# Edge counts built once, in the first pass, and kept in SBUF as bytes

## The edit

Pass 0 now also builds the counts of 75 of the 85 groups. A group's tiles are taken as two pairs and a single one, with windows of 20, 20 and 12 nodes. For each, VectorE makes the one-hots, TensorE multiplies them into one PSUM bank, and ScalarE copies the bank to bytes in `adjacency`. The hidden layer has one PSUM bank in place of two. The counts of a group are made one step after its messages: first pair, hidden layer, the message sum of the group before, second pair, edge weights, single tile.

Passes 1 and 2 widen these bytes to bf16, four pieces of a unit on ScalarE and one on VectorE, and multiply the rows by them; VectorE adds three windows a group. The last ten groups are gathered by GpSimd in one batch, with one-hots that VectorE makes; their sums stand after unit 12 of 15. VectorE splits h into its three parts, in place of GpSimd. The self interaction stands before pass 0, and the turn of h for layer 1 after the sums of pass 1.

```diff
-COUNTED, POOLED = (0, 1, 3), (2, 4)
+QS = (((0, 1), 0, 20), ((2, 3), 20, 20), ((4,), 40, 12))
+UNITS = 15
+KEPT = UNITS * UNIT
+BATCH = GROUPS - KEPT
+        adjacency = sb("adjacency", [128, KEPT, BLOCKS * CW], U8)
...
@@ TensorE, pass 0
+                def count(group, q):
+                    i, n, s, use, r, lap, a, kept, second, third, full = group
+                    tiles, off, w = QS[q]
+                    pe.wait_ge(edges_hot, a * NQ + (q + 1))
+                    if q or second:
+                        pe.wait_ge(counts_kept, a * NQ + q)
+                    for t in tiles:
+                        last = nc.tensor.matmul(counts_ps[:, 0:BLOCKS * w], row_hot[s][:, t, :],
+                                                column_hot[s][:, t, 0:BLOCKS * w], start=(t == tiles[0]),
+                                                stop=(t == tiles[-1]))
+                    last.then_inc(counted, 1)
...
                     def ahead(group):
+                        counting = group(-1) is not None and group(-1).kept
+                        if counting:
+                            count(group(-1), 0)
                         if group(2) is not None:
                             hidden(group(2))
+                        if group(-1) is not None:
+                            window(group(-1))
+                        if counting:
+                            count(group(-1), 1)
                         if group(1) is not None:
                             weights(group(1))
-                        window(group(0))
+                        if counting:
+                            count(group(-1), 2)
...
@@ ScalarE, pass 0
+            def keep_counts(group, q):
+                i, n, s, use, r, lap, a, kept, _, third, full = group
+                tiles, off, w = QS[q]
+                act.wait_ge(counted, a * NQ + (q + 1))
+                nc.scalar.copy(adjacency[:, bass.ds(i, 1), :].rearrange("p g (b w) -> p (g b) w", w=CW)[:, :, off:off + w],
+                               counts_ps[:, 0:BLOCKS * w].rearrange("p (b w) -> p b w", w=w)
+                               ).then_inc(counts_kept, 1)
...
@@ VectorE, pass 0
+            def edge_hots(group, q):
...
+                for t in tiles:
+                    vec.tensor_scalar(row_hot[s][:, t, :], columns[:TILE, 0:128],
+                                      src_p[:, bass.ds(i * GROUP + t, 1)], None, ALU.is_equal)
+                    last = vec.tensor_scalar(column_hot[s][:, t, 0:BLOCKS * w], columns[:TILE, 0:BLOCKS * w],
+                                             key_of[:, bass.ds(i * GROUP + t, 1)], None, ALU.is_equal)
+                last.then_inc(edges_hot, 1)
...
                 products(group(0))
+                edge_hots(group(0), 0)
+                sum_products(group(0))
+                edge_hots(group(0), 1)
                 if group(1) is not None:
                     factor_d(group(1))
-                sum_products(group(0))
+                edge_hots(group(0), 2)
...
@@ passes 1 and 2, TensorE
+                    def apply(u, c, again, ph=ph):
...
+                        for p in range(PIECES):
...
+                            for b in range(PIECE):
+                                last = nc.tensor.matmul(applied_ps[c], parts[:, p * PIECE + b, :],
+                                                        piece[p][0:TILE, :, b * CW:(b + 1) * CW],
+                                                        start=(p == 0 and b == 0),
+                                                        stop=(p == PIECES - 1 and b == PIECE - 1))
+                            last.then_inc(applied[ph - 1], 1)
...
@@ passes 1 and 2, VectorE
+                    def add_windows(windows, rows, row, g0, sem_of, before, after=None, ph=ph):
+                        for g in range(UNIT):
+                            _, at = nc.values_load_multi_w_load_instructions(
+                                row[0:1, bass.ds((g0 + g) * NQ, NQ)], engines=(mybir.EngineType.DVE,), min_val=0,
+                                max_val=NODES)
+                            for q, (tiles, off, w) in enumerate(QS):
+                                m = g * NQ + q
+                                if after is not None and m == 0:
+                                    dve.wait_ge(*after)
+                                elif before is not None or m:
+                                    dve.wait_ge(sem_of[ph - 1], (0 if before is None else before) + m)
+                                to = acc[0:rows, bass.ds(at[q], w)]
+                                vec.tensor_tensor(to, to, windows[0:rows, g, off:off + w], ALU.add
+                                                  ).then_inc(sem_of[ph - 1], 1)
...
+                    def unit(u, c, again, ph=ph, widen=widen, add_windows=add_windows):
+                        known = isinstance(u, int)
+                        if not (known and u == UNITS - 1):
+                            widen(u + 1, True)
+                        dve.wait_ge(applied[ph - 1], u * PIECES + PIECES)
...
```

More of the change, by code:

```diff
@@ L40 @@
 LAPS = [len(range(r, GROUPS, RING)) for r in range(RING)]
-Group = namedtuple("Group", "i n s use r lap second third full")
-UNIT = 5
-COUNTED, POOLED = (0, 1, 3), (2, 4)
[L48 to L52, removed]
+Group = namedtuple("Group", "i n s use r lap a kept second third full")
+QS = (((0, 1), 0, 20), ((2, 3), 20, 20), ((4,), 40, 12))
+NQ = len(QS)
+CW = sum(w for _, _, w in QS)
+MOST_W, LEAST_W = max(w for _, _, w in QS), min(w for _, _, w in QS)
+COUNTS = BLOCKS * MOST_W
+TABLE = 64
+MOST_PASSES = TABLE - 1
+UNIT = 5
+UNITS = 15
+KEPT = UNITS * UNIT
+PIECES = 5
+PIECE = BLOCKS // PIECES
+BANKS = 3
+BEFORE = 12
+BATCH = GROUPS - KEPT
+BATCH_TILES = BATCH * GROUP
+BATCHES = -(-GROUPS // BATCH)
+FRONT = BATCHES * BATCH - GROUPS
+HALVES = BATCH // UNIT
+ADDS = UNIT * NQ
 TURNED = 5
@@ new lines, in gnn, with sb_first @@
+        with ExitStack() as first:
+            def sb_first(name, shape, dt=F32):
+                return first.enter_context(nc.sbuf_tensor(name, shape, dt))
+            column_hot = [sb_first(f"column_hot{s}", [TILE, GROUP, COUNTS], BF16) for s in range(2)]
+            row_hot = [sb_first(f"row_hot{s}", [TILE, GROUP, 128], BF16) for s in range(2)]
+            prod = sb_first("prod", [TILE, GROUP, PATHS, MUL, MUL])
+            dprod = sb_first("dprod", [TILE, GROUP, 3, MUL])
+            z_v = [sb_first(f"z_v{s}", [TILE, GROUP, 3 * MUL]) for s in range(2)]
+            z_d = [sb_first(f"z_d{s}", [TILE, GROUP, MUL]) for s in range(2)]
+            distance = [sb_first(f"distance{s}", [TILE, GROUP, WINDOW]) for s in range(2)]
+            hot = [sb_first(f"hot{r}", [TILE, GROUP, WINDOW]) for r in range(RING)]
+            msg = [sb_first(f"msg{s}", [TILE, GROUP, ROWS]) for s in range(2)]
+            hid = [sb_first(f"hid{s}", [128, WIDTH]) for s in range(2)]
+            ef = [sb_first(f"ef{s}", [128, WIDTH]) for s in range(2)]
+            gath = [sb_first(f"gath{r}", [128, GROUP, FEAT]) for r in range(RING)]
+            src_slot = [sb_first(f"src_slot{r}", [128, GROUP], U32) for r in range(RING)]
+            columns = sb_first("columns", [128, COUNTS], I16)
+            w1 = sb_first("w1", [128, 2 * HID0])
+            b1 = sb_first("b1", [2 * HID0, 1])
+            w2_raw = sb_first("w2_raw", [128, WCOLS])
+            b2_raw = sb_first("b2_raw", [1, WCOLS])
+            w2 = sb_first("w2", [128, WCOLS])
+            bias_left = sb_first("bias_left", [1, WCOLS])
+            bias_parts = sb_first("bias_parts", [1, PARTS, WCOLS], BF16)
+            bias_rows = sb_first("bias_rows", [128, WCOLS], BF16)
+            bias_ones = sb_first("bias_ones", [128, TILE], BF16)
+            dst_raw = sb_first("dst_raw", [TILE, TILES], I32)
+            dst_rel = sb_first("dst_rel", [TILE, TILES])
+            src_f = sb_first("src_f", [TILE, TILES])
+            src_p = sb_first("src_p", [TILE, TILES])
+            src_b = sb_first("src_b", [TILE, TILES])
+            key = sb_first("key", [TILE, GROUPS, GROUP])
+            sh_all = sb_first("sh_all", [TILE, TILES, 4])
+            shc_all = sb_first("shc_all", [TILE, TILES, 3])
@@ L133, in gnn @@
+        piece = [sb(f"piece{p}", [128, UNIT, PIECE * CW], BF16) for p in range(PIECES)]
+        parts = sb("parts", [TILE, BLOCKS, 128], BF16)
+        batch_src = sb("batch_src", [128, BATCH_TILES], U32)
+        batch_rows = sb("batch_rows", [128, BATCH, GROUP, FEAT])
+        batch_hot = sb("batch_hot", [TILE, BATCH, GROUP, MOST_W])
+        inv_deg = sb("inv_deg", [ROWS, NODES])
+        h1_t = sb("h1_t", [HID1, NODES])
         xc = sb("xc", [TILE, BLOCKS, FEAT])
         sq = sb("sq", [TILE, BLOCKS, FEAT])
-        h = sb("h", [TILE, BLOCKS, FEAT])
@@ L176, in gnn @@
         ROW_ORDER = [[2, 0, 3, 1, 4], [1, 3, 2, 4, 0]]
[L177 to L183, removed]
+        hid_ps = psum[:, 5, 0:WIDTH]
+        window_ps = psum[0:ROWS, 6, 0:WINDOW]
+        counts_ps = psum[:, 7, :]
```

(194 more changed lines are left out.)

639 lines of the change are left out of this document (272 added, 367 removed).

## What the kernel has to compute

```
h = relu(layernorm(x))                                # 3125 nodes x 32
# tensor product, 53125 edges sorted by dst
w = (relu(edge_feat @ W1 + b1) @ W2 + b2)             # 4 x 8 x 8 for every edge
m = products of h[src], edge_sh and w                 # 8 + 24 values for every edge
x = x + segment_sum(m, dst) + SI * (h @ si)           # self interaction
h = relu(layernorm(x))
def sage(x, W_l, b, W_r):
    agg = segment_sum(x[src], dst) / max(degree, 1)
    return agg @ W_l + b + x @ W_r
out = x + sage(relu(sage(h, W1_l, b1, W1_r)), W2_l, b2, W2_r)
```

## The kernel as it stood

| | |
|---|---|
| median of 3 runs | 1184.68 us (1173.9 to 1184.79) |
| profiled execution | 1175.89 us, span 1174.0 us |
| busy | PE 883.6, DVE 847.2, POOL 828.7, ACT 540.7 us |
| chain that ended last | POOL 30%, issue 23%, PE 21%, DMA 12%, DVE 7%, ACT 3% |
| pass 0 | from about 41 us (first VectorE work on gathered rows) to 584.7 us (last window added) |
| pass 1 | its splitting of h begins at 598.75 us, last window added at 862.5 us |
| pass 2 | its h is ready at 885 us |

### One profiled run, no edit

One profiled execution on the slowest core, in us unless ns is written; L12 is line 12 of the kernel. 1 busy time (PEld: TensorE's weight loads), 2 busy tenths in 40 slices (PEclk: granted clock), 3 DMA queues, 4 the chain that ended last, 5 costly groups with the idle time before them and its releaser, 6 DMA issues.

```text
span 1174.0 us, 27575 instructions
## 1 busy us (share of the span) xinstructions
PE 883.6 (75%) x7271; PEld 580.3 (49%) x7271; DVE 847.2 (72%) x2085; ACT 540.7 (46%) x1814; POOL 828.7 (71%) x799
## 2 busy tenths in 40 slices
PE   2568777777768777777967788887785878778885
PEld 1345445555545455544845455554553545445554
DVE  5588888888888888888698576776538756666662
ACT  3355555455555455555234444554432344444442
POOL 3677777777777777777246877777825778887873
PEclk9687877777777777778568898998887989989896
DMA  2111111111111111111020000000000000000000
GB/s 99 29 28 27 24 27 27 24 27 27 24 27 27 24 27 27 25 26 24 5 59 12 10 12 11 11 11 11 11 5 20 10 11 11 11 11 11 11 11 21
DMA packets 35603, 25.04 MB, mean 21 GB/s; under 512 B 16330, under 2 KB 34517, under 8 KB 35480
## 3 DMA queue, kind: packets, MB, share of 16 engines
q0 software_dynamic: 24480, 12.58, 7.8%
q1 hardware_dynamic: 9724, 10.31, 3.8%
q10 hardware_dynamic: 1372, 1.82, 0.5%
HBM read 23.03 MB, written 1.61 MB: 21 GB/s over the span
## 4 chain that ended last, share of the span: by engine, by line
POOL 30%; issue 23%; PE 21%; DMA 12%; DVE 7%; ACT 3%; DVEq 1%; POOLq 1%; ACTq 0%; SPq 0%
POOL gath L426 19%; POOL pool_rows L457 11%; DMA pool_rows<-table,pool_src 9%; PE psum L786 7%; PE psum L810 3%; DMA gath<-table,src_slot 3%; PE psum L723 3%; DVE column_hot L1107 2%; PE psum L694 2%; PE psum L797 2%; PE psum L710 1%; ACT distance L535 1%; PE psum L842 1%; PE psum L747 1%; DVE row_hot L1105 1%
## 5 line engine op out<-in xcount | busy, mean ns | idle before, releaser
L426 POOL DMA_INDIRECT gath<-table,src_slot x425 | 403.7, 950 | 150.4 <-issue 124.0
L457 POOL DMA_INDIRECT pool_rows<-table,pool_src x340 | 402.5, 1184 | 119.0 <-issue 95.4
L786 PE MATMUL psum<-column_hot,row_hot 125*128 125x432 bf16 x1530 | 316.1, 363 | 17.7 <-DVE column_hot L1107 11.3
L1107 DVE TENSOR_SCALAR column_hot<-columns,key 125x1200 bf16<-125x1200 int16 x510 | 268.1, 526 | 0.0
L1105 DVE TENSOR_SCALAR row_hot<-columns,src_p 125x125 bf16<-125x125 int16 x510 | 135.3, 265 | 141.8 <-PE psum L786 140.7
L786 PEld LDWEIGHTS psum<-column_hot,row_hot 125*128 125x128 bf16 x1530 | 152.4, 105 | 148.2 <-issue 35.9
L723 PE MATMUL psum<-hot,msg 125*96 125x48 f32 x850 | 110.6, 287 | 125.3 <-DVE msg L999 121.6
L710 PE MATMUL psum<-w,hid 64*125 64x256 f32 x850 | 200.1, 497 | 0.0
L535 ACT ACTIVATE distance<-const,dst_rel 125x48 f32<-125x48 f32 x765 | 188.1, 324 | 0.3
L988 DVE TENSOR_REDUCE msg<-prod 125x240 f32<-125x1920 f32 x85 | 182.1, 2143 | 0.1
L723 PEld LDWEIGHTS psum<-hot,msg 125*96 125x96 f32 x850 | 98.8, 199 | 165.0 <-DVE msg L999 164.9
(11 more groups left out here) (117 smaller groups left out, 720.3 us busy)
## 6 DMA issues: line engine op xcount, KB each, us to landing
gath<-table,src_slot POOLq DMA_INDIRECT x425
pool_rows<-table,pool_src POOLq DMA_INDIRECT x340, 2.4
ef<-in_ef_t_dram SPq DMA_DIRECT2D x85, 46.9 KB
ef<-in_ef_t_dram SPq DMA_DIRECT2D x85, 31.2 KB
table<-h ACTq DMA_DIRECT2D x3, 390.6 KB
inv_deg<-inv_row SPq DMA_DIRECT2D x1, 1171.9 KB, 6.9
sh_all<-in_sh_dram SPq DMA_DIRECT2D x1, 830.1 KB
x<-in_x_dram SPq DMA_DIRECT2D x1, 390.6 KB
```

Source lines behind the costliest of these rows:

```text
L426: pool.indirect_dma_start(out=gath[r][:, t, :], out_offset=None, in_=tables[0], in_offset=bass.IndirectOffsetOnAxis(ap=src_slot[r][:, t:t ...
L457: pool.indirect_dma_start(out=pool_rows[s][:, t, :], out_offset=None, in_=tables[ph], in_offset=bass.IndirectOffsetOnAxis(ap=pool_src[s][: ...
L786: last = nc.tensor.matmul(counts_ps[c][:, i, 0:z - a], row_hot[:, e, :], column_hot[:, e, a:z], start=(t == 0), stop=(t == GROUP - 1))
L1107: vec.tensor_scalar(column_hot[:, e, :], columns[:TILE, :], key[:, bass.ds(tile, 1)], None, ALU.is_equal).then_inc(edges_hot[ph - 1], 1)
```

## Timing with the edit

Slower: a run takes 3.9% more time than it did.

The kernel took 1226.63 us (median of 4 runs, 1226.23 to 1228.81) against 1182.53 us before: a ratio of 1.0391, 95% interval 1.0334 to 1.0447. The execution profiled before was a shorter one than the median, so the two spans (1174.0 and 1224.2 us) lie 50.2 us apart and the medians 44.1 us.

| stretch | before, us | after, us | difference |
|---|---|---|---|
| start to pass 0's last window | 0 to 584.4 | 0 to 688.0 | +103.6 |
| to the splitting of h | 14.3 | 15.1 | +0.8 |
| pass 1, to its last window | 263.7 | 237.0 | -26.7 |
| layer 1 between the passes | 22.5 | 22.4 | -0.1 |
| pass 2, to its last window | 274.6 | 247.2 | -27.4 |

The account below looks back on a forecast made before the run. Pass 0 was taken as bound by GpSimd's gathers, then by VectorE's comparisons; passes 1 and 2 by VectorE's window sums. 1180 + 109 - 230 (107 and 123 from the passes) - 12 = 1047, plus some 10: 1057 us, range 1000 to 1120.

Parts of the forecast that it names:

- three of both make about 1.5 us a group, 7.5 us a unit of five, 9 us with its widened piece: Passes 1 and 2, VectorE: three dependent window sums and three register loads a group, about 1.5 us, set the pace.
- The price of 0.24 us a load: Passes 1 and 2: each register load holds VectorE 0.24 us, from nine loads that held it 2.19 us.
- The two other terms of the unit: Passes 1 and 2, VectorE: dependent window sums 0.23 us apart, and a widened piece taking a unit from 7.5 to 9 us.
- The ten gathered groups: Passes 1 and 2: the groups still gathered add some 18 us to the 157 us forecast.
- The second pass before: Pass 2 of the kernel before: taken as about 280 us, from which 123 us were to be saved.
- The 102 copies of counts: Passes 1 and 2: 102 copies were to fall out of the count passes, with 255 pairs of comparisons and their matmuls.
- The new bound of pass 0: Pass 0: ten added comparisons make VectorE replace GpSimd's gathers as bound, about 7.7 us a group for 6.25, +109 us.
- 10 us for a longer start: Start of the kernel: some 10 us added to the sum of 1047 us.
- 12 us less for the self interaction at the end: End of the first pass: the self interaction leaves it, -12 us.
- counts and byte copies fit beside VectorE's work: Pass 0: five count matmuls and three byte copies a group fit beside VectorE's 7.7 us.
- ScalarE's four pieces: Passes 1 and 2: widening four pieces a unit, an estimate of 5 us, stays under VectorE's 9 us.
- The strongest way to slower: Single count bank and lower clock stretch pass 0's step to 9.5 us (+244), loads double, passes save 60 each: 1302 us; chance 0.06.

## Looking back

### Why the prediction was wrong

**The main cause, which the prediction mis-sized.** Passes 1 and 2 became a chain on VectorE in which fetching addresses costs more than the sums. For every group VectorE's queue loads three window addresses and tests their range. That left VectorE idle for 1.6 to 1.8 us in four groups of five, while the three sums need 0.78 us. The next load stands behind the waits of these sums, and the sums behind the load, so only the first load of a unit hides in part, under the widening of a piece (about 0.5 us idle). Over both passes this idle time was 265 us, and with the addresses fixed and the loads left out the kernel took 922.5 us, 304 us less than with them (some 30 us of it, as an estimate, because the sums then followed each other more closely). Against the 103 us that pass 0 lost, the passes won back only 27 us each, and the kernel became 3.9% slower.

**The failing step: "three of both make about 1.5 us a group, 7.5 us a unit of five, 9 us with its widened piece".** It measured 2.55 us a group and 13.48 us a unit. What lacked was a term: the instructions that test each loaded value, 0.28 us a value with their gaps, 0.84 us a group, were put at nothing. With these tests left out and all else kept the kernel took 1078.1 us, 9.2% faster than before and within 21 us of the 1057 us that were forecast; a unit took 9.06 us where 9 were forecast, though a group took 1.70 us and not 1.5, as the first load of a unit hides under its piece. The cause of the slip is a reading. The price of 0.24 us a load came from 2.19 us of idle time ahead of a window sum that followed nine loaded values in the kernel before. VectorE's queue at that place, the instructions of the load's line from 836 to 841 us (count: shortest, median, longest in ns, first and last start):

```profile
L1074 DVEq FUSED_REGOPS  x9: 183/183/190, 837.6 to 839.8; - x9
L1074 DVEq SEQ_ASSERT  x9: 23/23/33, 837.8 to 840.0; - x9
L1074 DVEq TENSOR_LOAD <-base_row x1: 852/852/852, 836.7 to 836.7; - x1
```
```profile
837.66 0.51 DVE L1107 TENSOR_SCALAR column_hot<-columns,key 125x1200 bf16<-125x1200 int16 x1
```

The nine values came in one load of 0.85 us, which was over at 837.5 us, while the last comparison on VectorE ended only at 838.2 us; so the load does not stand in the idle time at all. The nine tests ran from 837.6 to 840.0 us, 0.28 us each, and filled the idle time but for its last 0.3 us. What the prediction called loads were the tests, and the load was hidden. The new passes pay both, and the prediction paid for one. That three times 0.24 us comes close to the 0.745 us of the new load is luck. The two other terms of the unit were near: the sums (0.23 us each forecast, 0.78 us for three measured) and the widened piece.

**Smaller misses.** The ten gathered groups, put at 18 us, took some 33 (from 868.7 to 902.0 us in pass 1). The second pass before was taken as 280 us; it was 274.6. The 102 copies of counts that were to leave each pass are those of both passes together, which enters no sum.

**What held.** The new bound of pass 0: VectorE was to replace the gathers at about 7.7 us a group, +109 us, and with 10 us for a longer start and 12 us less for the self interaction at the end, +107 us. It measured 7.7 us and +103.6 us up to the last window, with the first product 13 us later. With the comparisons left out and TensorE's counts and ScalarE's copies kept, pass 0 ended at 584.7 us, as before the change. That it ended at the very time of before is a sum of parts that cancel, the later start among them. The claim that counts and byte copies fit beside VectorE's work held too. So did the claim that ScalarE's four pieces, put at 5 us, would stay under VectorE's chain: they took 4.80 us, and set the pace only once the loads were gone (4.7 us a unit).

**The rival that came true by half.** The strongest way to slower named two things together, the count bank handed between TensorE and ScalarE and register loads at twice their price. The first did not happen: pass 0 ran at 7.7 us a group and not at the 9.5 us named, at a granted clock of 0.84 against 0.77 before from 100 to 400 us. The second did, in effect, with 1.59 us of load and tests for three values in place of 0.72, and the saving was lower still than the 60 us a pass that were named: 27. It got a chance of 0.06, though the whole saving hung on one price read from one row.

**What a load costs.** By the medians 15 values in one load took 3385 ns, five 1183 and three 745 ns, about 220 ns for each further value, and taking one load for five saved only 42 us. The Trainium skill, in "Runtime: NRT & Kernel Launch", section "Instruction fetch mechanics", speaking of the register loads that the runtime adds around a kernel, puts one at about 200 ns for each register even in bulk. Most loads of these traces, which read SBUF, come near that figure; ten of the 34 loads of 15 values do not, at 1547 to 1577 ns, about 100 ns a value.

### What to carry to other kernels

Count the values that an engine's queue must load into registers, and the tests of each, not only the work they address: here splitting one window into three tripled the values to 510, and at about 0.5 us each, load and test, they cost more than the sums (0.78 us for three). Where load, wait and sum stand in one queue in that order, little overlaps; look in the chain of waits for the queue's own time beside the engine's. Before an idle time is taken as the price of an instruction, look at which instructions the queue ran in just that time: here the load had run under other work, and its tests filled the gap.

### What the runs showed of the hardware that was not expected

A test of a loaded value costs more than loading one more: 0.19 us of register instruction and 0.02 us of assertion, 0.28 us with the gaps, against 0.22 us in most loads.

The price of a load also goes by where its first value stands. In the kernel before and in the run with one load a unit, every load that began at a place divisible by four in its row was short: loads of five values took 601 to 625 ns, of nine 852 and 859, of fifteen 1547 to 1577. The other loads of five took 1181 to 1206 ns and of fifteen 3381 to 3405. The loads of three in the change took 740 to 769 ns wherever they began. No run tried to make use of this.

In pass 1 the granted clock of TensorE fell to a mean of 0.62 (0.90 in pass 1 of the kernel before), between its levels of 1.2 and 2.4 GHz, after waits of about 9 us in each unit. It did not set the pace: TensorE's 4.4 us of matmuls a unit stood beside 9 us of waiting for VectorE's piece, and with the range tests left out a unit fell to 9.06 us with the clock at 0.66 in that pass. Without the loads it was 0.84.

In pass 0 of the change a load of one value, the address of each group's window, took 305 ns (300 to 319 over 85 loads). The Trainium skill, in "DMA: Bandwidth & Descriptors", section "Latency and other measured facts", puts the floor of a `tensor_load` at about 600 ns; the measurement decides.
